# Moving five steps inside a block of local attention, and a layer norm's deviation into PSUM

## The chip, the cores and the metric

The kernel runs on the eight cores of one Trainium2 chip. Each core computes 256 of the 2048 tokens of the output, without exchange: it recomputes the older tokens that its own tokens need. The metric is the device time in microseconds of the slowest core. A core has five engines that run their own instruction queues in order: TensorE (PE, matmuls and transposes into the accumulator memory PSUM), VectorE (DVE), ScalarE (ACT), GpSimd (POOL) and SyncE (SP), which issues DMAs. They wait for each other only by semaphores. GpSimd reads and writes SBUF, here never PSUM.

## The reference, cut to what matters

```python
h = layernorm(x) * (1 + ca) + sa
x = x + ga * causal_attention(h)              # 16 heads over 2048 tokens
h = layernorm(x) * (1 + cb) + sb              # the entry norm of the local part
for i in range(6):                            # the local layers
    x = attn_layer(shift_tokens(x)) + x       # windows: a query sees 32 keys back, 16 heads of 64
    x = ffn_layer(shift_tokens(x)) + x
x_out = x_before + gb * h_after_the_layers

def attn_layer(x):                            # q, k normed per head, rotated, scaled
    sim  = q @ k.T * 8, masked outside the window
    attn = softmax(sim)
    return (attn @ v) @ Wo

def ffn_layer(x):
    xn = (x - mean) / sqrt(var + 1e-5) * g + bln
    a, gate = split(xn @ W1 + b1)             # 2 x 341 columns
    return a * gelu(gate) @ W2 + b2
```

Everything is float32.

## The kernel before, in words

The program has three parts, one after the other: `causal_attention` (to about 479 us), `windowed_layers` (to about 1065 us) and `write_out`. The change touches only the second.

**Data.** Tokens lie along the free dimension, features on the 128 partitions: `xa` (two buffers, by parity of the layer) and `xb` hold x with the shift built in, since the upper 64 partitions are written one column further on. So every write of x is two instructions, one for each half of the partitions, and, if it covers a certain column, a third one of a single column (`finish_x`, L1539), which zeroes it on the first core.

**Phases and blocks.** Each of the six layers is cut into an older and a newer span of tokens (`s` = 0, 1), and each span into two halves of the heads (`g` = 0, 1). That makes 24 phases. A phase is cut into one to three blocks of 60 to 94 queries, 50 blocks in all, and a block handles 8 heads at once. Queries and keys of a phase are made by its stream, in four tiles: project (matmul), square (ScalarE), squares (matmul that sums them), logarithm and exponential (ScalarE), products with rotation tables (`parts`, VectorE, L1557), their sum (`rot`, GpSimd, L1247) and rescale (VectorE, L1565).

**A block's own steps** are: scores (mask and 32 small matmuls), max (VectorE: maximum L1574, then subtraction L1578), values (matmul, copied by ScalarE), exp (ScalarE, L1293), divide (VectorE sums L1584 and inverts L1588, GpSimd multiplies all probabilities L1256), turn 0 and turn 1 (four transposes each on TensorE L1438, each copied to SBUF by ScalarE L1318, both through the same PSUM bank) and weigh (attention times values, copied by ScalarE L1310). When the last block of a phase is weighed, its output projection follows, and after g = 1 the feed-forward pieces of that span: mean, variance, normalise, three gates, gelu, product, down.

**The order** is written out by a planner, `layers_steps`, as one list. Every engine goes through the same list and issues its own share of each step, so the list sets each queue's order. A block has five places, 0 to 4. The block's own steps are put at fixed places; the turns and the weighing belong to the one or two blocks before. Behind each place `fill` adds the due steps of the streams (by what is left of the phase) and one piece of the feed-forward list. With the weighing at place 1, the output comes at place 1, mean at 2, variance at 3, normalise at 4, the gates at 0, 1, 2 of the next block, gelu at 3, product at 4, nothing at 0, down at 1. If no matmul step lies between turn 0 and turn 1, an `idle` step is put there: ten small filler matmuls (L1353). Such a block is called light in what follows; one with gates a gate block; one with stream steps a stream block.

**The norm.** Mean: TensorE averages over the partitions, VectorE subtracts (`center`, L1605), ScalarE squares. Variance: TensorE averages, ScalarE takes the logarithm (L1331, from PSUM to the SBUF tile `rstd_l`) and the exponential of minus half (L1333, in place). Normalise: VectorE multiplies `center` by it (L1614, in place), then writes `xn` (L1624) for the gates. The entry norm (`None` in the step list) has no layer; its tiles are three `parts` buffers, and it ends in the two halves of `xa[0]` (L1618) instead of `xn`.

**PSUM banks.** Two banks, 2 and 3, take turns for all side uses: squares, values, mean, variance, output, down. TensorE waits on `side_free` for the use two back. Pair banks 0 and 1 do the same for project and gate; where a span is wider than 256 columns a gate needs both banks.

**Fillers.** `keep_busy` and `fill` issue matmuls of no use ahead of some waits of TensorE (L1348, L1353); ahead of the first projection there are 66.

Of the kernel before, what the change touches and what calls it, by code (L numbers as in the profile page):

```python
# [920 lines left out]
def ffn_pieces(l, s):  # L921
    return [[("mean", l, s)], [("variance", l, s)], [("normalise", l, s)],
            *([("gate", l, s, m)] for m in range(len(HID_TILES))), [("gelu", l, s)], [("product", l, s)], [], [("down", l, s)]]
# [5 lines left out]
def layers_steps():  # L929
# [7 lines left out]
    def turn(half):  # L937
        nonlocal turned
        if half and [step[0] for step in steps if step[0] in PE_KINDS][-1] == "turn":
            steps.append(("idle", turned))  # L940
        steps.append(("turn", turned, half))
        turned += half
# [36 lines left out]
    for j, (p, k) in enumerate(ITEMS2):  # L979
        l, s, g = PHASES[p]  # L980
        if k == 0 and l + 1 < DEPTH:
            steps += [("tables", l + 1, 2 * (2 * s + g) + f) for f in range(2)]
        for place in range(SLOTS):
            if place == 0:
                steps += [("scores", j), ("max", j), ("values", j)]
            elif place == 1:
                if weighed < j - 1:
                    weigh()
                steps.append(("exp", j))
            elif place == 2 and turned < j:  # L990
                turn(0)
            elif place == 3:
                steps.append(("divide", j))
                if turned < j:
                    turn(1)
            fill(slots(p) - SLOTS * k - place)
        while SLOTS * (k + 1) == slots(p) and p + 1 < len(PHASES) and streams[p + 1]:

            if not may_stream(p + 1) and not ffn:
                if turned <= j:  # L1000
                    turn(0)
                    turn(1)
                weigh()
            fill(0)
# [36 lines left out]
VALUES_SIDE = [n["side"] for n, step in STEPS2 if step[0] == "values"]  # L1041
PAIR_WIDTHS = [pair_width(*step) for n, step in STEPS2 if "pair" in counts_of(*step)]


def windowed_layers(nc, io, keep):

    with ExitStack() as ctx:
# [62 lines left out]
        normed, xn_ready = sem("normed"), sem("xn_ready")  # L1110
# [149 lines left out]
        def _(act):  # L1260
# [6 lines left out]
            for n, (kind, *args) in STEPS2:  # L1267
# [59 lines left out]
                elif kind == "variance":  # L1327
# [3 lines left out]
                    nc.scalar.activation(rstd[:, 0:w], side(use)[:, 0:w], ACT.Ln, bias=lncols[:, 0:1]).then_inc(side_free[use % 2], 1)  # L1331
                    act.wait_ge(side_free[use % 2], use // 2 + 1)
                    nc.scalar.activation(rstd[:, 0:w], rstd[:, 0:w], ACT.Exp, scale=-0.5).then_inc(rstd_ready, 1)  # L1333
# [182 lines left out]
        def _(v):  # L1516
# [28 lines left out]
            for n, (kind, *args) in STEPS2:  # L1545
# [63 lines left out]
                elif kind == "normalise":  # L1609
                    l, s = args  # L1610
                    c0, w = places(l, s)
                    center, _, rstd = norm_tiles(l)
                    v.wait_ge(rstd_ready, n["ln"] + 1)
                    nc.vector.tensor_tensor(center[:, 0:w], center[:, 0:w], rstd[:, 0:w], ALU.mult).then_inc(normed, 1)  # L1614
                    v.wait_ge(normed, n["ln"] + 1)
                    if l is None:
                        for rows, cols in both_halves(c0, w):
                            ins = nc.vector.tensor_scalar(xa[0][rows, cols], center[rows, 0:w], gates[rows, 2:3],  # L1618
                                                          gates[rows, 3:4], ALU.mult, ALU.add)
                        finish_x(ins, xa[0], c0, w, xa_ready)  # L1620
                        v.nop().then_inc(xn_ready, 1)
                        continue
                    wait_weights(v, ffn_in, FF_DMAS, l)
                    nc.vector.tensor_scalar(xn[:, 0:w], center[:, 0:w], ffcols[:, l % 2, 0:1], ffcols[:, l % 2, 1:2],  # L1624
                                            ALU.mult, ALU.add).then_inc(xn_ready, 1)
# [184 lines left out]
```

## Time and profile before

| | us |
|---|---|
| median of three runs | 1070.52 |
| lowest, highest | 1069.13, 1070.77 |
| the profiled execution | 1070.69 |
| its longest span (core 0) | 1068.9 |
| its shortest span (core 3) | 1058.0 |
| start of the local layers on core 0 | about 479.5 |

A span goes from the first to the last instruction of a core. The page of the profile is that of the slowest core. A row of a timeline gives start, duration, engine, line of the kernel, operation, output from inputs, shape and count, and in brackets how long the engine had been idle and for whom it waited. PE is TensorE's matmuls, PEld its weight loads. PEclk is the clock that TensorE was granted, 1.00 being 2.4 GHz and 0.50 being 1.2 GHz.

### The profile page before, as it was taken

Reading aid. Unit: us, or ns where it says so; the run is one execution under the profiler, and the core shown is the slowest. Engines: PE = TensorE matmul, PEld = TensorE weight load, DVE = VectorE, ACT = ScalarE, POOL = GpSimd, SP = SyncE. Lnnn points to the kernel's source line nnn. Section 1 sums busy time; section 2 is a strip of 40 time slices with the busy share of each in tenths; the row PEclk is TensorE's granted clock in tenths of the full one; section 3 lists DMA queues with packets and bytes.
Section 4 is the critical chain, followed back from the end, with each engine's and each line's share of the span. In section 5 each row is a group of like instructions: output and inputs, shape, how many; then the busy total and the mean of one; then the engine's idle time right before and its main releaser. Section 6 shows DMA issues by size and latency. Waiting matters only on the chain. (4 is left out here: it accounts for less than half of the span.)

```text
span 1068.9 us, 19813 instructions; the slowest of 8 cores (1058.0 to 1068.9 us)
## 1 busy us (share of the span) xinstructions
PE 978.9 (92%) x7220; PEld 652.2 (61%) x7220; DVE 775.7 (73%) x1135; ACT 518.1 (48%) x984; POOL 468.8 (44%) x409
## 2 busy tenths in 40 slices
PE   5779999998999999998898899999999999998997
PEld 2454445444544454456676677677777777777876
DVE  3776986699569957646775788688878877876663
ACT  3524434444534444443544556366665655664542
POOL 4123783378428843646342344333434434432310
PEclk9999999999999999998989999899999999999999
DMA  7147125413531354307000004000400400400000
GB/s 212 35 107 170 33 64 122 91 30 73 120 75 29 75 119 102 52 3 173 1 2 2 1 2 100 2 1 2 100 2 2 100 1 2 100 2 2 1 2 6
DMA packets 85071, 56.51 MB, mean 53 GB/s; under 512 B 57744, under 2 KB 67438, under 8 KB 84078
## 3 DMA queue, kind: packets, MB, share of 16 engines
q1 hardware_dynamic: 84592, 54.72, 22.8%
q8 instruction: 59, 0.97, 0.4%
q10 hardware_dynamic: 384, 0.52, 0.2%
q14 instruction: 36, 0.29, 0.1%
HBM read 23.63 MB, written 0.13 MB: 22 GB/s over the span
## 5 line engine op out<-in xcount | busy, mean ns | idle before, releaser
L494 ACT ACTIVATE pt<-ps 128x460 f32<-128x460 f32 (+3 forms) x256 | 126.9, 519 | 202.5 <-PE ps L645 147.0
L412 POOL TENSOR_TENSOR keysum<-pt,keysum 128x460 f32<-128x460 f32 (+3 forms) x148 | 174.0, 1175 | 104.6 <-ACT pt L494 91.5
L792 DVE TENSOR_REDUCE mpart<-ps 128x1 f32<-128x1024 f32 (+3 forms) x128 | 139.9, 1118 | 59.6 <-PE ps L617 39.9
L1256 POOL TENSOR_TENSOR probs<-probs,rden_l 86x944 f32<-86x944 f32 (+4 forms) x50 | 87.6, 1751 | 207.5 <-DVE rden_l L1588 207.5
L1247 POOL TENSOR_TENSOR rot<-parts 128x344 f32<-128x344 f32 (+6 forms) x96 | 89.5, 937 | 142.4 <-DVE parts L1557 142.2
L644 PE MATMUL ps<-qx,kx 128*128 128x460 f32 (+3 forms) x256 | 119.6, 467 | 14.1 <-ACT pt L494 9.8
L663 PE MATMUL ps<-pt,vv 128*64 128x460 f32 (+3 forms) x512 | 110.5, 543 | 0.0
L1421 PE MATMUL ps<-qk 32*86 32x118 f32 (+4 forms) x1600 | 103.5, 267 | 4.7
L1421 PEld LDWEIGHTS ps<-qk 32*86 32x86 f32 (+4 forms) x1600 | 82.7, 148 | 32.9 <-issue 17.9
L644 PEld LDWEIGHTS ps<-qx,kx 128*128 128x128 f32 x256 | 48.9, 191 | 76.4 <-issue 62.0
L1376 PE MATMUL ps<-xa,shared_a 128*128 128x204 f32 (+13 forms) x384 | 81.8, 345 | 12.1 <-DVE parts L1557 4.9
L645 PE MATMUL ps<-qm,km 128*128 128x460 f32 (+3 forms) x256 | 91.9, 359 | 0.0
L1299 ACT ACTIVATE vb<-ps 118x512 f32<-118x512 f32 (+4 forms) x50 | 29.9, 597 | 121.2 <-PE ps L1395 121.1
L1386 PE MATMUL ps<-square,headones 128*128 128x204 f32 (+13 forms) x384 | 82.3, 338 | 3.7 <-ACT square L1273 2.2
L1376 PEld LDWEIGHTS ps<-xa,shared_a 128*128 128x128 f32 x384 | 62.7, 196 | 26.8 <-issue 11.7
L811 DVE TENSOR_TENSOR keysum<-pt,keysum 128x460 f32<-128x460 f32 (+2 forms) x76 | 66.9, 880 | 8.8 <-ACT pt L494 7.5
L1386 PEld LDWEIGHTS ps<-square,headones 128*128 128x128 f32 x384 | 62.2, 191 | 14.3 <-ACT square L1273 11.2
L1557 DVE TENSOR_TENSOR parts<-ps,shared_b 128x344 f32<-128x344 f32 (+7 forms) x96 | 49.1, 560 | 28.7 <-ACT square L1273 23.7
L1574 DVE TENSOR_REDUCE negmax<-ps 86x8 f32<-86x944 f32 (+4 forms) x50 | 54.9, 1098 | 20.7 <-PE ps L1421 20.6
L1565 DVE SCALAR_TENSOR_TENSOR qk<-rnorm,rot 128x344 f32<-128x344 f32 (+6 forms) x96 | 69.1, 748 | 0.2 <-DVE xb L1539 0.2
L617 PE MATMUL ps<-kx,qx 64*128 64x512 f32 x128 | 60.6, 488 | 7.8 <-DVE parts L773 3.8
L1273 ACT ACTIVATE square<-ps 128x344 f32<-128x344 f32 (+6 forms) x96 | 46.1, 480 | 32.4 <-PE ps L1376 31.8
(170 smaller groups left out, 1911.2 us busy)
## 6 DMA issues: line engine op xcount, KB each, us to landing
kx<-shared_a SPq DMA_DIRECT2D x48, 128.0 KB, 2.4
km<-shared_a SPq DMA_DIRECT2D x48, 128.0 KB, 2.4
kx<-shared_b SPq DMA_DIRECT2D x24, 256.0 KB, 3.4
shared_a<-in_Wqkv SPq DMA_DIRECT2D x24, 256.0 KB, 6.3
qx<-shared_c SPq DMA_DIRECT2D x64, 64.0 KB, 2.0
wv_l<-in_Wqkv SPq DMA_DIRECT2D x6, 512.0 KB, 6.0
wo_l<-in_Wo SPq DMA_DIRECT2D x6, 512.0 KB, 5.7
qm<-shared_c SPq DMA_DIRECT2D x32, 64.0 KB, 2.8
```

The lines of the kernel that those rows point to most:

```text
L412: nc.gpsimd.tensor_tensor(out, new, old, ALU.mult if first else ALU.add).then_inc(summed[False], 1)
L494: nc.scalar.activation(pt[:, (KB * n + kb) % PT_BUFFERS, q], score_bank(x)[:, q], ACT.Exp, scale=DH ** -0.5).then_inc(pt_ready, 1)
L644: nc.tensor.matmul(bank[:, q0:CH], kx[u][:, keys], qx[u][:, q0:CH], start=True, stop=False)
L645: mm = nc.tensor.matmul(bank[:, q0:CH], km[u][:, keys], qm[u][:, q0:CH], start=False, stop=not own)
L663: nc.tensor.matmul(out_bank(h)[DH * half:DH * half + DH, q], vv[:, b, h % GROUP, :], pt[:, (KB * h + b) % PT_BUFFERS, q], start=b < 2, sto ...
L792: nc.vector.tensor_reduce(mpart[:, h % 2, i, k:k + 1], slot(n)[:, 0:k1 - k0], AX.X, ALU.max)\
L1247: nc.gpsimd.tensor_tensor(rot[:, u, :, 0:cols], parts[:, u, 0, :, 0:cols], parts[:, u, 1, ::-1, 0:cols], ALU.add).then_inc(added, 1)
L1256: nc.gpsimd.tensor_tensor(buf, buf, rden[0:queries, j % 2, :].unsqueeze(2) .to_broadcast([queries, HEADS_AT_ONCE, keys]), ALU.mult).then_i ...
L1376: mm = nc.tensor.matmul(halves(use)[:, f, :], wqk[:, l % 2, i % 2 * 2 + f, quad:quad + P], xa[l % 2][:, c0:c0 + cols], start=True, stop=True)
L1386: mm = nc.tensor.matmul(side(n["side"])[:, 0:cols], headones[:], square[:, tile_no(p, i) % TILE_BUFFERS, f, 0:cols], start=f == 0, stop=f ...
L1421: mm = nc.tensor.matmul(banks[0:queries, r, b, d, 0:keys], qk[row:row + HALF, p % PHASE_BUFFERS, 2 * d, f, q0:q0 + queries], qk[row:row + ...
L1565: nc.vector.scalar_tensor_tensor(out=qk[:, p % PHASE_BUFFERS, i, :, 0:cols], in0=rnorm[:, tile_no(p, i) % TILE_BUFFERS, 0:cols].unsqueeze( ...
```

## The change

The planner gives other places: the exponential goes from place 1 to place 2, behind turn 0; turn 0 stays at 2 and turn 1 at 3; the divide step goes from place 3 to place 4. The weighing stays at place 1. Of the feed-forward list, gate 1 goes one place later, gate 2 shares the next with gelu, and the list keeps its length. The orders of VectorE and GpSimd change only by the divide step and by gates 1 and 2; the order of ScalarE by the exponential; that of TensorE by gates 1 and 2.

In the norm the exponential now writes into the variance's own PSUM bank, VectorE multiplies with `center` into the same place, and `xn` (at the entry `xa`) is made from there. The bank is released when that is done, and no longer by the logarithm.

```diff
 def ffn_pieces(l, s):
     return [[("mean", l, s)], [("variance", l, s)], [("normalise", l, s)],
-            *([("gate", l, s, m)] for m in range(len(HID_TILES))), [("gelu", l, s)], [("product", l, s)], [], [("down", l, s)]]
+            [("gate", l, s, 0)], [], [("gate", l, s, 1)], [("gate", l, s, 2), ("gelu", l, s)], [("product", l, s)], [], [("down", l, s)]]
...
             if place == 0:
                 steps += [("scores", j), ("max", j), ("values", j)]
-            elif place == 1:
-                if weighed < j - 1:
-                    weigh()
+            elif place == 1 and weighed < j - 1:
+                weigh()
+            elif place == 2:
+                if turned < j:
+                    turn(0)
                 steps.append(("exp", j))
-            elif place == 2 and turned < j:
-                turn(0)
-            elif place == 3:
+            elif place == 3 and turned < j:
+                turn(1)
+            elif place == 4:
                 steps.append(("divide", j))
-                if turned < j:
-                    turn(1)
...
-                    nc.scalar.activation(rstd[:, 0:w], side(use)[:, 0:w], ACT.Ln, bias=lncols[:, 0:1]).then_inc(side_free[use % 2], 1)
-                    act.wait_ge(side_free[use % 2], use // 2 + 1)
-                    nc.scalar.activation(rstd[:, 0:w], rstd[:, 0:w], ACT.Exp, scale=-0.5).then_inc(rstd_ready, 1)
+                    nc.scalar.activation(rstd[:, 0:w], side(use)[:, 0:w], ACT.Ln, bias=lncols[:, 0:1]).then_inc(rstd_logged, 1)
+                    act.wait_ge(rstd_logged, n["ln"] + 1)
+                    nc.scalar.activation(side(use)[:, 0:w], rstd[:, 0:w], ACT.Exp, scale=-0.5).then_inc(rstd_ready, 1)
...
-                    nc.vector.tensor_tensor(center[:, 0:w], center[:, 0:w], rstd[:, 0:w], ALU.mult).then_inc(normed, 1)
+                    scaled = side(use)[:, 0:w]
+                    nc.vector.tensor_tensor(scaled, center[:, 0:w], scaled, ALU.mult).then_inc(normed, 1)
                     v.wait_ge(normed, n["ln"] + 1)
                     if l is None:
                         for rows, cols in both_halves(c0, w):
-                            ins = nc.vector.tensor_scalar(xa[0][rows, cols], center[rows, 0:w], gates[rows, 2:3],
+                            ins = nc.vector.tensor_scalar(xa[0][rows, cols], scaled[rows, :], gates[rows, 2:3],
                                                           gates[rows, 3:4], ALU.mult, ALU.add)
                         finish_x(ins, xa[0], c0, w, xa_ready)
+                        v.wait_ge(xa_ready, 1)
+                        v.nop().then_inc(side_free[use % 2], 1)
                         v.nop().then_inc(xn_ready, 1)
                         continue
...
-                    nc.vector.tensor_scalar(xn[:, 0:w], center[:, 0:w], ffcols[:, l % 2, 0:1], ffcols[:, l % 2, 1:2],
-                                            ALU.mult, ALU.add).then_inc(xn_ready, 1)
+                    nc.vector.tensor_scalar(xn[:, 0:w], scaled, ffcols[:, l % 2, 0:1], ffcols[:, l % 2, 1:2],
+                                            ALU.mult, ALU.add).then_inc(side_free[use % 2], 1)
+                    v.wait_ge(side_free[use % 2], use // 2 + 1)
+                    v.nop().then_inc(xn_ready, 1)
```

## Rows read from the trace of the kernel before

**Rows 1.** Spans and mean granted clock, cores 0 and 3.
```profile
core 0: 1068.9 us, clock 0.980
...
core 3: 1058.0 us, clock 0.993
```

**Rows 2.** Stretch table of core 0: length, busy us of each engine, PEclk.
```profile
860.00:900.00 40.00, 37.99 (x383) 29.22 (x382) 31.09 (x58) 23.52 (x51) 15.15 (x16) 1.00 0.01 1
```

**Rows 3.** TensorE's waits from 492 us: us in all, times, longest.
```profile
PE ps L1438 <- ACT probsT L1318: 5.9, 10, 1.0
...
PE ps L1376 <- issue: 4.4, 1, 4.4
PE ps L1499 <- DVE hidden L1632: 2.5, 6, 0.9
...
PE ps L1386 <- ACT square L1273: 2.2, 6, 1.1
...
PE ps L1499 <- DVE xn L1624: 1.4, 2, 0.9
...
PE ps L1438 <- POOL probs L1256: 0.3, 1, 0.3
```

**Rows 4.** Timeline of the entry, 480 to 498 us, and one bias pass.
```profile
481.68 0.66 DVE L1605 TENSOR_TENSOR parts<-x1T,ps 128x480 f32<-128x480 f32 x1 [0.86 <-POOL hidden L1227]
...
485.52 1.20 DVE L1614 TENSOR_TENSOR parts<-parts 128x480 f32<-128x480 f32 x1 [3.18 <-ACT parts L1333]
486.75 5.16 DVE L1618 TENSOR_SCALAR xa<-parts,gates 64x480 f32<-64x480 f32 x2
487.63 4.02 POOL L1233 CAST maskqb<-probs 96x4608 bf16<-96x4608 f32 x1
491.95 0.21 DVE L1539 TENSOR_SCALAR xa<-xa,edge 64x1 f32<-64x1 f32 x1
492.26 3.99 PE L1376 MATMUL ps<-xa,shared_a 128*128 128x258 f32 x8 [4.43 <-issue]
...
592.35 0.47 DVE L1632 TENSOR_SCALAR gelu<-ps,ffcols 128x258 f32<-128x258 f32 x1
```

**Rows 5.** Stretch table of core 0, behind the pause.
```profile
492.00:498.00 6.00, 5.74 (x13) 4.44 (x14) 2.42 (x5) 1.26 (x2) 1.10 (x1) 0.50 0.71 108
```

**Rows 6.** The multiply of the norms: shortest, median, longest ns; one instance.
```profile
L1614 DVE TENSOR_TENSOR center<-center,rstd_l x12: 339/1538/1817, 588.1 to 1056.5; 128x172 f32<-128x172 f32 x6, 128x258 f32<-128x258 f32 x1, 128x222 f32<-128x222 f32 x1, 128x188 f32<-128x188 f32 x1
...
735.89 1.86 POOL L1256 TENSOR_TENSOR probs<-probs,rden_l 94x1008 f32<-94x1008 f32 x1 [4.85 <-DVE rden_l L1588]
736.14 1.82 DVE L1614 TENSOR_TENSOR center<-center,rstd_l 128x172 f32<-128x172 f32 x1 [0.32 <-ACT rstd_l L1333]
```

**Rows 7.** Timeline of a light block, 567 to 570 us.
```profile
567.28 0.51 PE L1438 MATMUL ps<-ident,probs 86*118 86x86 f32 x4
...
567.95 0.99 ACT L1293 ACTIVATE probs<-probs 86x944 f32<-86x944 f32 x1
568.85 0.44 ACT L1318 ACTIVATE probsT<-ps 118x344 f32<-118x344 f32 x1
...
569.34 0.51 PE L1438 MATMUL ps<-ident,probs 86*118 86x86 f32 x4 [0.98 <-ACT probsT L1318]
```

**Rows 8.** Timeline: division and next transposes, gate and stream block.
```profile
788.02 1.76 POOL L1256 TENSOR_TENSOR probs<-probs,rden_l 86x944 f32<-86x944 f32 x1 [5.35 <-DVE rden_l L1588]
...
788.78 1.61 DVE L1638 TENSOR_TENSOR hidden<-hidden,gelu 128x564 f32<-128x564 f32 x1 [0.84 <-ACT gelu L1339]
...
791.57 0.46 PE L1438 MATMUL ps<-ident,probs 86*118 86x86 f32 x4
...
935.57 2.01 POOL L1256 TENSOR_TENSOR probs<-probs,rden_l 86x944 f32<-86x944 f32 x1 [1.73 <-DVE rden_l L1588]
...
938.53 0.46 PE L1438 MATMUL ps<-ident,probs 86*118 86x86 f32 x4
```

**Rows 9.** Stretch table of core 0, behind a light block.
```profile
678.00:686.00 8.00, 7.91 (x62) 5.25 (x62) 3.12 (x4) 1.67 (x4) 1.76 (x1) 0.57 0.01 3
```

More of the change, by code:

```diff
@@ L1041 @@
 VALUES_SIDE = [n["side"] for n, step in STEPS2 if step[0] == "values"]
+VARIANCE_SIDE = [n["side"] for n, step in STEPS2 if step[0] == "variance"]
 PAIR_WIDTHS = [pair_width(*step) for n, step in STEPS2 if "pair" in counts_of(*step)]
@@ L1109, in windowed_layers @@
         center_ready, csquare_ready, rstd_ready = sem("center_ready"), sem("csquare_ready"), sem("rstd_ready")
-        normed, xn_ready = sem("normed"), sem("xn_ready")
+        rstd_logged, normed, xn_ready = sem("rstd_logged"), sem("normed"), sem("xn_ready")
         gelu_ready, hidden_ready, xa_ready = sem("gelu_ready"), sem("hidden_ready"), sem("xa_ready")
@@ L1611, in _ @@
                     c0, w = places(l, s)
-                    center, _, rstd = norm_tiles(l)
+                    center, use = norm_tiles(l)[0], VARIANCE_SIDE[n["ln"]]
                     v.wait_ge(rstd_ready, n["ln"] + 1)
-                    nc.vector.tensor_tensor(center[:, 0:w], center[:, 0:w], rstd[:, 0:w], ALU.mult).then_inc(normed, 1)
+                    scaled = side(use)[:, 0:w]
+                    nc.vector.tensor_tensor(scaled, center[:, 0:w], scaled, ALU.mult).then_inc(normed, 1)
                     v.wait_ge(normed, n["ln"] + 1)
```

## The prediction

> **What bounds the kernel now.** I read the spans and clocks of the cores first, then the page's busy shares, then the stretch table of the local layers, then TensorE's waits, and only then single moments. The eight cores do the same work; core 0 ends last at 1068.9 us and core 3 first at 1058.0, and the granted clock differs the same way, 0.980 against 0.993 [rows 1]. In the local layers, which run from about 480 us to the end, TensorE is busy 37.99 of 40 us while VectorE has 31.09 and ScalarE 23.52 [rows 2]. So TensorE's own queue sets the pace, and another engine's saving counts only where TensorE stands still for it. The table of its waits says where: 5.9 us for the copies of transposed probabilities (ten times, at most 1.0 each), 4.4 us once, put down to issue, 2.5 us on gate matmuls for the VectorE pass that empties their bank, 2.2 us for squares, 1.4 us for the normed tokens, and only 0.3 us for GpSimd's division [rows 3]. Almost all the change can give back is in that table, plus what the clock loses.
>
> The profiled execution took 1070.7 us, 1.8 more than its longest span; the median of the runs is 1070.5. I subtract from the first and then 0.2 for the median.
>
> **Part 1, the norm in PSUM, at the entry.** The 4.4 us wait is the start of the local layers. VectorE multiplies (L1614, 1.20 us), then writes the two halves of xa (L1618, 5.16 us for two), then one column (L1539, 0.21 us), and TensorE starts 0.1 us behind [rows 4]. The pair L1618 spans GpSimd's cast of 4.02 us and ends 0.26 us after it: the two engines exclude each other. A multiply with one operand in PSUM, L1605, did the same 480 columns in 0.66 us while GpSimd was writing tables, and a tensor_scalar out of PSUM, L1632, needed 0.47 us for 258 columns [rows 4]. For the xa halves, 480 columns out of PSUM, I estimate 0.66 us each, as L1605 for the same width, and take 1.3 for the two (bounds: twice 0.47, and the present 5.16). After the change L1614 reads one operand from PSUM and L1618 reads nothing else, so: 485.52 + 0.66 + 1.3 + 0.05 + 0.21 = 487.8, and TensorE starts at about 488.0 in place of 492.26. Its fillers end at 487.83 (492.26 less 4.43), so they don't cap this. **4.3 us.** The one-column L1539 still works in SBUF; should it be stopped by the cast until 491.65, 0.4 us are left. I don't expect that, as it moves one element. Writing a VectorE result to PSUM has no row in this trace; between nothing lost and as slow as L1614 now, 1.20 us, I take L1605's 0.66, the nearest form.
>
> The Trainium skill ("SBUF — State Buffer", SBUF: two separate sides) says that a VectorE instruction with two SBUF inputs, or in a two-port mode, and a GpSimd one lock each other out for a whole instruction; the entry rows agree, with the end 0.26 us behind the cast. Against the change speaks "VectorE: DVE Perf Modes" (Why PSUM operands drop a tier): a PSUM operand bars float32 from the double rate. By that rule, and L1632's time, the two would lose some 0.4 us together against an undisturbed run out of SBUF; no row here shows them undisturbed, so the sum stays.
>
> The clock: in 492 to 498 us, straight behind that pause, the granted clock is 0.50, the 1.2 GHz level [rows 5], where a steady stretch has 1.00, the 2.4 GHz level [rows 2]. The pause of 4.43 us is what stood ahead of the fall; without it I expect none. The bound is nothing, or half of the 5.74 us TensorE was busy, 2.9. Part of the matmul time is hidden beside VectorE's products and rescales, so I take **2.3 us**.
>
> **Part 2, the same two instructions in the twelve norms of the layers.** L1614 takes 339 ns at best and 1538 in the median, over widths of 86 to 258 columns [rows 6]. The instance at 736.14 starts inside GpSimd's division (735.89, 1.86 us) and ends 0.21 behind it [rows 6]. With an operand in PSUM I put it at its best, 0.34, and L1624 at no more than L1632's 0.47. That is some 1.2 us of VectorE for each of eleven. But in the steady blocks this lies beside scores and values matmuls: TensorE's waits for xn are two, 1.4 us in all [rows 3]. One of them, 0.9 us, is the norm whose gates follow with nothing between, and goes; the other is the last norm, where GpSimd rests and nothing changes. **0.9 us.** The Exp now written to PSUM I price as before, and the two added waits (for the logarithm, and the empty instruction that signals xn) at 0.05 us each, hidden but for those two norms. The side bank is now held from the variance matmul until xn is written, some 2 us longer. The next matmul that wants this very bank is two side uses on, the values of the block after next (in the other places the down step or squares), several us later: nothing.
>
> **Part 3, the exponential behind the first copy.** In a light block, TensorE transposes the first half at 567.28, runs ten fillers, and then waits 0.98 us, because ScalarE does the exponential (567.95, 0.99 us) ahead of the copy (568.85) [rows 7]. With the transposes' copy issued first it can start at 567.8 and end at 568.25, before the fillers are through. So the wait goes whole. The exponential moves to 568.25, 0.3 us later, and with it the sum and GpSimd's division. The ten waits make 5.9 us; one (a pause for keep-warm matmuls near the end) and the smallest stay, and where the division becomes the limit I count 0.4 back. Squares behind the exponential of block 1 give 1.1 of the 2.2 us. **5.8 us** together; the bounds are 0 and 8.1.
>
> **Part 4, the division one place later.** Sum, reciprocal and GpSimd's product now come behind the stream step of place 3: one rescale (0.7 us), or four products of parts (about 2 us), or in a gate block the last bias pass (0.8 us). This costs only if the first transpose of the next block then waits. In a gate block: division from 788.02 for 1.76 us, transposes at 791.57, a slack of 1.8 us [rows 8]. The last gate now comes after the second transposes, so the sum starts 0.8 us later, and as gelu's result is then already there, the hidden product follows the reciprocal at once and can take the port before GpSimd: another 0.7. Together 1.5 of 1.8. The hidden product itself, 1.61 us now beside the division [rows 8], would end some 0.8 us sooner, and the down matmuls wait for it, though TensorE is hardly there earlier. Net of both, I take a loss of **0.5 us** over the kernel (bounds: 5 lost, 2 won). In exchange the rescale no longer stands under a division.
>
> **Part 5, gates a place later.** Of the 2.5 us for emptied banks [rows 3] most is one wide norm (258 columns) whose gates share both banks; there the bias passes remain the chain. The narrow ones get a place between gate 0 and gate 2. **0.8 us.** Gelu needs gate 2's bias pass, now later, but ScalarE loads its table meanwhile.
>
> **Later falls of the clock.** Core 0 shows 0.57 over 678 to 686 us, 3.4 us of clock lost, right after a light block with such a pause [rows 9]. Closing the pauses should keep some of these off; on core 3 the mean is 0.993, so most of them are avoidable. I take **3.0 us**, out of 0 to 7.
>
> Sum: 4.3 + 2.3 + 0.9 + 5.8 - 0.5 + 0.8 + 3.0 = 16.6. 1070.7 - 16.6 - 0.2 = 1053.9, given as 1054.
>
> **Rivals.** (a) The clock falls stay or return at other places, as light stretches remain (fillers, transposes): 16.6 less 5.3 leaves 11.3, thus 1059. For it: core 3, with the same program and so the same pauses, has lost far less clock [rows 1], so the pauses alone don't decide. (b) PSUM doesn't free the multiply and the xa pair at entry (the column write is stopped, or writing PSUM is slow): parts 1 and 2 and the clock's 2.3 fall away: 1070.5 - 9.1 = 1061.4. Against: L1605's 0.66 beside GpSimd. (c) The order isn't worth anything since a light block is then paced by scores, maximum, exponential, sum, division, transposes: 5.8 and 0.8 go, 1060.5; with (a), 1065. (d) Slower: the division comes late in every block. It decides from 1.8 us of delay in gate blocks and from 1.0 in a tight stream block (division 935.57 for 2.01 us, transposes at 938.53 [rows 8]); each us beyond costs a us of TensorE in 48 blocks. To eat 16.6 us it must be 0.35 us beyond on average: 1071 and more; at 0.5 beyond, 1078. Against: VectorE is idle 9 of 40 us [rows 2], the present wait for it is 0.3 us [rows 3]. (e) The change does what it says in the order but the entry is then held by something else, as GpSimd's cast before its first addition at 491.65: worth 0.4 to 2 us, 1056.
>
> **Numbers.** Forecast case, 1049 to 1058: 0.55. (a) 0.14. (b) 0.06. (c) 0.10. (d) 0.05. (e) 0.10, inside or beside the forecast case's range. The range 1047 to 1063 leaves out (d) and the worse half of (b) with (c). A measurement of this kernel tells 0.2% (2 us) from no change: faster 0.93, same 0.02, slower 0.05.
>
> **What would show it.** The first projection of the local layers within 0.3 us behind the fillers, the xa pair at 1.3 to 1.4 us; no 0.50 stretch there; L1614's median under 0.45 us; TensorE's wait for probability copies under 1.5 us in sum; its wait for GpSimd's division not above 2 us. Wrong would be: xa still ending with the cast, or waits for the division of many us.

## The result: 1045.8 us, 24.8 us less than before

The changed kernel takes 1045.79 us in the median against 1070.64 us, a ratio of 0.9759 with a 95% interval of 0.9736 to 0.9781. Forecast were 1054 in a range of 1047 to 1063: the direction is right, but the gain is half as large again as the 16.6 us of my sum, and the time lies 1.2 us under the range. Ratios in this document leave out disturbed executions, in which the cores of a die show a lower granted clock and the time is longer; medians are over all executions.

All cores end between 1038.1 and 1043.0 us. The cores' ends and clocks, where [rows 1] had 1068.9 at 0.980 and 1058.0 at 0.993:

```profile
core 0: 1043.0 us, clock 0.993
...
core 3: 1038.7 us, clock 0.998
```

The stretch table of core 0 after (columns as in [rows 2]: length, busy us of PE, PEld, DVE, ACT and POOL, granted clock, DMA share, GB/s) shows a granted clock of 1.00 around the start of the projections, where [rows 5] had 0.50, and a TensorE that is busier in a steady stretch than in [rows 2]:

```profile
488.00:494.00 6.00, 5.49 (x52) 4.45 (x50) 3.97 (x7) 1.87 (x4) 5.77 (x5) 1.00 0.98 181
...
860.00:900.00 40.00, 38.54 (x388) 29.70 (x388) 30.29 (x60) 24.66 (x54) 15.80 (x17) 1.00 0.10 16
```

TensorE's waits in the local layers after (engine, line, waited for: us in all, times, longest), beside [rows 3]. Copies of transposed probabilities go from 5.9 to 1.9 us, the issue wait from 4.4 to 0.3, emptied gate banks from 2.5 to 1.1; the wait for GpSimd's division rises from 0.3 to 1.0. The 0.6 at L1631 is the wait for the tokens of the last norm:

```profile
PE ps L1377 <- DVE parts L1558: 4.0, 12, 0.6
...
PE ps L1439 <- ACT probsT L1319: 1.9, 7, 0.4
PE ps L1387 <- ACT square L1274: 1.9, 5, 0.7
...
PE ps L1500 <- DVE hidden L1638: 1.1, 3, 0.7
PE ps L1439 <- POOL probs L1257: 1.0, 2, 0.5
PE ps L1377 <- DVE xa L1540: 0.8, 1, 0.8
...
PE ps L1500 <- DVEq L1631: 0.6, 1, 0.6
...
PE ps L1512 <- DVE hidden L1644: 0.5, 2, 0.3
...
PE ps L1377 <- issue: 0.3, 1, 0.3
```

The same table of before (from 492 us) has three more rows, which matter for the missed part of the gain. They are the projections' waits for emptied banks (`parts`) and for the new x, and the wait of the down matmuls for the hidden product. They go from 4.9 to 4.0, from 2.0 to 0.8 and from 1.1 to 0.5:

```profile
PE ps L1376 <- DVE parts L1557: 4.9, 12, 1.2
...
PE ps L1376 <- DVE xa L1539: 2.0, 4, 0.6
...
PE ps L1511 <- DVE hidden L1638: 1.1, 4, 0.4
```

The entry after, on core 0 (timeline: start, us, engine, line). The multiply takes 0.66 us and the pair of xa 1.57; the pair now ends 3.3 us ahead of the cast beside it (489.33 + 4.02), not behind it as in [rows 4]. The column write ends at 490.26, and TensorE follows:

```profile
487.13 0.57 ACT L1334 ACTIVATE ps<-parts 128x480 f32<-128x480 f32 x1
487.74 0.66 DVE L1616 TENSOR_TENSOR ps<-parts,ps 128x480 f32<-128x480 f32 x1 [3.16 <-ACT ps L1334]
488.44 1.57 DVE L1620 TENSOR_SCALAR xa<-ps,gates 64x480 f32<-64x480 f32 x2
489.33 4.02 POOL L1234 CAST maskqb<-probs 96x4608 bf16<-96x4608 f32 x1
...
490.05 0.21 DVE L1540 TENSOR_SCALAR xa<-xa,edge 64x1 f32<-64x1 f32 x1
...
490.36 2.09 PE L1377 MATMUL ps<-xa,shared_a 128*128 128x258 f32 x8 [0.27 <-issue]
```

A light block after, core 0, as [rows 7]: the copy at 560.24 stands ahead of the exponential at 560.60, and the second transposes follow the fillers without the 0.98 us of wait:

```profile
559.69 0.51 PE L1439 MATMUL ps<-ident,probs 86*118 86x86 f32 x4
...
560.24 0.46 ACT L1319 ACTIVATE probsT<-ps 118x344 f32<-118x344 f32 x1
560.60 0.98 ACT L1294 ACTIVATE probs<-probs 86x944 f32<-86x944 f32 x1
...
560.75 0.51 PE L1439 MATMUL ps<-ident,probs 86*118 86x86 f32 x4
```

**Where the time went.** I cut the local layers of all eight cores at the first score matmul of each of the 50 blocks, and took for every block the shortest of the eight cores. That leaves a fall of the clock out wherever at least one core is spared it: what remains is order and waits. (Block 49 runs to the end and holds a fall there on every core of every kernel, so its differences under 0.4 us say little.) In the table "entry" runs from the centring of x (L1606, before L1605) to the first projection, "first stream" from there to block 0; the last line is what core 0 lost ahead of all this.

| core 0, us | before | after | shorter by | forecast |
|---|---|---|---|---|
| entry | 10.58 | 6.43 | 4.15 | 4.3 |
| first stream (clock) | 14.01 | 11.62 | 2.4 | 2.3 |
| 50 blocks, undisturbed | 554.50 | 540.53 | 14.0 | 7.0 (0.9 + 5.8 - 0.5 + 0.8) |
| falls of the clock in the blocks | | | 7.7 | 3.0 |
| global layer ahead of them, chance | | | -2.3 | 0 |

The sum is the 25.9 us between the two spans. Two terms are right, the other two are half of what was measured or less: 7.0 us are missing in the blocks and 4.7 in the falls. The last line hid 2.3 of that. It is chance: the code up to the centring is the same in every kernel here, and the centring starts on core 0 anywhere from 477.9 to 483.9 us in their traces.

By blocks, the 14.0 are: the light blocks 3.9 (0.99 each in 5 and 6, 0.91 in 16, 0.79 in 44, 0.34 in 2, nothing in 4 and 14, -0.14 in 49) and block 1 0.5, less 1.0 in blocks 3 and 46; block 45, where the gates follow their norm with nothing between, 1.15; seven long blocks behind a gate block (9, 19, 23, 27, 31, 35, 43) 4.1; the ten gate blocks 3.2, of which 8, 22, 26, 30, 34 and 42 have 2.6; six short stream blocks (20, 24, 28, 32, 36, 40) 1.35; the rest 0.7.

### The profile page after: what moved, and what is told of

It reads as the page before. It is cut to its first block and busy times, and to the rows that moved or that the text cites. A ratio compares the mean times of both kernels' runs of the same rounds, so it can differ in the third digit from the quotient of the medians.

```text
span 1043.0 us, 19826 instructions; the slowest of 8 cores (1038.1 to 1043.0 us)
## 1 busy us (share of the span) xinstructions
PE 963.5 (92%) x7220; PEld 643.6 (62%) x7220; DVE 755.4 (72%) x1135; ACT 517.9 (50%) x984; POOL 471.2 (45%) x409
## 5 line engine op out<-in xcount | busy, mean ns | idle before, releaser
L1257 POOL TENSOR_TENSOR probs<-probs,rden_l 86x944 f32<-86x944 f32 (+4 forms) x50 | 90.3, 1806 | 176.7 <-DVE rden_l L1589 176.7
L644 PE MATMUL ps<-qx,kx 128*128 128x460 f32 (+3 forms) x256 | 119.5, 467 | 16.5 <-ACT pt L494 12.2
L1422 PE MATMUL ps<-qk 32*86 32x118 f32 (+4 forms) x1600 | 101.4, 264 | 4.7
L1377 PE MATMUL ps<-xa,shared_a 128*128 128x204 f32 (+13 forms) x384 | 78.7, 336 | 5.4 <-DVE parts L1558 4.0
L1377 PEld LDWEIGHTS ps<-xa,shared_a 128*128 128x128 f32 x384 | 60.3, 190 | 18.6 <-DVE parts L1558 8.2
L1319 ACT ACTIVATE probsT<-ps 118x344 f32<-118x344 f32 (+4 forms) x100 | 43.8, 438 | 47.0 <-PE ps L1439 46.8
```

The source lines that it names most:

```text
L644: nc.tensor.matmul(bank[:, q0:CH], kx[u][:, keys], qx[u][:, q0:CH], start=True, stop=False)
L1257: nc.gpsimd.tensor_tensor(buf, buf, rden[0:queries, j % 2, :].unsqueeze(2) .to_broadcast([queries, HEADS_AT_ONCE, keys]), ALU.mult).then_i ...
L1377: mm = nc.tensor.matmul(halves(use)[:, f, :], wqk[:, l % 2, i % 2 * 2 + f, quad:quad + P], xa[l % 2][:, c0:c0 + cols], start=True, stop=True)
L1422: mm = nc.tensor.matmul(banks[0:queries, r, b, d, 0:keys], qk[row:row + HALF, p % PHASE_BUFFERS, 2 * d, f, q0:q0 + queries], qk[row:row + ...
```

## Experiments

Twelve kernels. Letters of theories in the quoted texts belong to those texts; mine are told in words. "Blocks" is the undisturbed sum described above, as a difference to before; in e4 and e5 all eight cores show a fall in block 3, and the number in brackets is without its 1.6 us.

| kernel | us | blocks shorter by |
|---|---|---|
| changed kernel | 1045.8 | 14.0 |
| e1 order only | 1059.7 (best 1051.2) | 12.5 |
| e2 norm only | 1064.4 (best 1056.0) | 2.9 |
| e3 before, more fillers | 1065.9 | -1.8 |
| e4 changed, no fillers in light blocks | 1055.5 | 12.2 (13.9) |
| e5 changed, old exponential | 1063.9 (one run) | 0.4 (2.0) |
| e6, e9 changed, old division | 1041.8 (one run); 1044.2 | 13.7 |
| e7 changed, old gates | 1051.3 (best of two) | 8.6 |
| e8 before, no lock by GpSimd | 1056.7 (one run) | 5.7 |
| e10 division old in 17 blocks | 1042.0 | 15.3 |
| e11 fewer fillers | 1039.4 | 18.0 |
| e12 e10 and e11 | 1039.4 | 19.4 |

### The order alone, the norm alone

e1 is the changed kernel with the norm's deviation and product back in SBUF:

```diff
-nc.scalar.activation(side(use)[:, 0:w], rstd[:, 0:w], ACT.Exp, scale=-0.5).then_inc(rstd_ready, 1)
+nc.scalar.activation(rstd[:, 0:w], rstd[:, 0:w], ACT.Exp, scale=-0.5).then_inc(rstd_ready, 1)
...
-nc.vector.tensor_tensor(scaled, center[:, 0:w], scaled, ALU.mult).then_inc(normed, 1)
+nc.vector.tensor_tensor(center[:, 0:w], center[:, 0:w], rstd[:, 0:w], ALU.mult).then_inc(normed, 1)
```

> Only the order is changed (exponential, division, gates at their new places); the norm stays in SBUF as before, at the entry and in the layers. Theory A (the gain has three separate sources: entry about 6.2 us, order about 14 us, later clock falls about 5 us on the slowest cores): the first projection still waits 4.4 us and the clock falls behind it, the blocks behind it are together 11 to 14 us shorter than before on a core without clock falls, TensorE's wait for the probability copies drops from 5.9 to about 2, and the later clock falls are gone: some 1052 us. Rival B (most of the block gain is the norm's relief of VectorE, not the order): the blocks are only 6 to 8 us shorter, 1058 us or more.

e2 is before with the norm in PSUM and nothing else, so the changed kernel with the old order:

```diff
-            [("gate", l, s, 0)], [], [("gate", l, s, 1)], [("gate", l, s, 2), ("gelu", l, s)], [("product", l, s)], [], [("down", l, s)]]
+            *([("gate", l, s, m)] for m in range(len(HID_TILES))), [("gelu", l, s)], [("product", l, s)], [], [("down", l, s)]]
```

> Only the norm is changed (deviation and scaled tokens in PSUM, entry and layers); exponential, division and gates stay at their old places. Theory A: projection 4.2 us earlier, scores of block 0 another 1.9 us closer to it, the blocks behind only 1 to 2 us shorter, the pauses in light blocks of 1.0 us still there and with them the later clock falls: some 1062 to 1063 us. Rival B: the blocks get 6 to 8 us shorter, 1057 us.

Measured: e1 has a ratio of 0.9801 (0.9707 to 0.9895), e2 0.9895 (0.9789 to 1.0002), so in time alone e2 isn't clear of no change; the readings are from the blocks. The order gives 12.5 of the 14.0 us of blocks; beside the changed kernel e1 lacks 1.15 in block 45, where the norm's multiply runs beside a division (1.64 us in e1, 0.34 in e8 without it), and 0.4 in block 8. The norm alone gives 2.9 in the blocks, so the two overlap by 1.4. In e2 the entry is 6.43 us and the first stream 11.62, on all cores: these two terms belong to the norm. It keeps falls of the clock at 558, 667 and 937 us on core 0; with the new order as well, none is left there. The order alone doesn't remove them all, as I had expected: e1 has five falls of 3.4 us, at 539 to 542 us on four cores and at 665 on one.

In e1 not every core kept the wait at entry. Core 0, with all operands in SBUF, does as in [rows 4]:

```profile
484.78 1.21 DVE L1617 TENSOR_TENSOR parts<-parts 128x480 f32<-128x480 f32 x1 [3.19 <-ACT parts L1336]
486.02 5.16 DVE L1621 TENSOR_SCALAR xa<-parts,gates 64x480 f32<-64x480 f32 x2
486.50 0.45 POOL L1234 CAST identb<-ident 128x128 bf16<-128x128 f32 x1
486.90 4.02 POOL L1236 CAST maskqb<-probs 96x4608 bf16<-96x4608 f32 x1
```

Core 4 of the same execution:

```profile
484.57 0.66 DVE L1617 TENSOR_TENSOR parts<-parts 128x480 f32<-128x480 f32 x1 [3.18 <-ACT parts L1336]
485.27 1.60 DVE L1621 TENSOR_SCALAR xa<-parts,gates 64x480 f32<-64x480 f32 x2
...
486.97 4.02 POOL L1236 CAST maskqb<-probs 96x4608 bf16<-96x4608 f32 x1
```

There the multiply takes 0.66 and not 1.21 us, so the pair ends at 486.87, 0.10 before the cast begins. The multiply itself is the race. On core 4 it starts 0.02 us ahead of one of GpSimd's table writes (484.57 against 484.59), on core 0 together with one (484.78). What follows is decided by it: on core 0 the second half of xa starts at 486.82, inside GpSimd's small cast (486.50, 0.45 us), and has to let the large one (486.90) through as well, though that starts 0.08 us later. Core 6 does the same. On both the entry takes 6.49 us and the clock doesn't fall. PSUM doesn't make the instructions faster than an undisturbed run out of SBUF, 0.66 and 1.57 against 0.66 and 1.60: it takes the race away. The 0.4 us that I had set beside the sum as a possible loss to PSUM operands don't show. The Trainium skill ("SBUF — State Buffer", SBUF: two separate sides) says that whichever of the two engines starts first keeps the shared ports for its whole instruction. The multiply agrees with it on core 4, and on core 0, where the two start together, GpSimd has them.

### Do falls of the clock follow the pauses?

e3 is before with 138 fillers in place of 66 at the entry, and 24 in place of 10 between the transposes of a light block. e4 is the changed kernel with 0 in place of these 10.

```diff
-                            fill(pair_bank(use)[:, 0:P], 66 if p == 0 else 18)
+                            fill(pair_bank(use)[:, 0:P], 138 if p == 0 else 18)
...
-                    fill(side(n["side"])[:, 0:P], 10)
+                    fill(side(n["side"])[:, 0:P], 24)
```

> The kernel before with more filler matmuls only: 138 in place of 66 ahead of the first projection (they fill its 4.4 us wait), and 24 in place of 10 between the two transposes of a light block (they fill its 1.0 us wait). No wait gets shorter. If the clock falls come from these pauses (theory C), the granted clock stays at 1.00 in 492 to 498 us and behind the light blocks, scores of block 0 come 1.9 to 2.4 us closer to the first projection, and the time falls by 2 at the entry and by up to 7 on the cores with later falls: about 1062 us. If the falls have another cause (rival D), they stay and the time stays at 1070.

> The kernel after the change, without the ten filler matmuls between the two transposes of a light block; the pause is then idle, the copy that TensorE waits for is as early as before. Theory C (pauses in light blocks bring the clock down): clock falls of the 0.50 level come back behind some light blocks on most cores, each worth up to 3 us, 1048 to 1053 us. Rival D: no falls, and the time stays at 1045.8.

Measured: e3 1065.89 us, ratio 0.9931 (0.9896 to 0.9966). It still has the wait for xa but fills it, and the falls at the entry and at 541, 565 and 675 us are gone; what is left are one or two falls of 3.4 us from 885 us on, on seven cores. Behind the filled wait the first stream takes 11.6 us in place of 14.0, with no step moved: that term of the table is the clock's. e4 takes 1055.45 us, 9.7 more than the changed kernel. Stretch tables of core 0, e3 behind the entry and e4 behind its light blocks:

```profile
494.00:500.00 6.00, 5.76 (x26) 4.35 (x25) 3.94 (x7) 3.82 (x8) 2.31 (x2) 1.00 0.73 131
```

```profile
566.00:583.00 17.00, 16.31 (x102) 10.99 (x100) 5.81 (x8) 4.31 (x9) 2.86 (x3) 0.55 0.00 1
```

In e4 falls stand behind the light blocks on all eight cores, from 3.4 us to 17.1 us long, while its blocks, apart from block 3, in which no core is spared, are as long as the changed kernel's. What each lacks is 0.72 us of filler matmuls. The pause that this opens in the light block at 561 us on core 0 is 0.59 us. So light blocks with pauses of well under 1 us already stand ahead of falls to the 1.2 GHz level; filling them, by fillers or by better order, keeps most falls away. The rival, that falls come from the light work itself wherever it stands, is out for the light blocks up to 700 us: e3 and the changed kernel have the same light work there without them. Which property of a light block decides is not shown. The length of its pause alone doesn't: core 3 of before has pauses of 0.98 us and no fall between the entry and 1050 us, all cores of e4 have shorter ones and falls, and e4 takes away work and adds a pause at once. The Trainium skill ("TensorE: Matmul & The Clock Gate", Why this matters for your kernels) names long idle gaps of TensorE between bursts as what drops its throughput. The pauses here are short, and the falls come all the same; the measurement decides.

### One move at a time taken back

e5 puts the exponential back to place 1 (first diff), e6 and e9 the division to place 3 (second), e7 the gates, gelu and product (the diff of e2).

```diff
             elif place == 1:
                 if weighed < j - 1:
                     weigh()
+                steps.append(("exp", j))
             elif place == 2:
                 if turned < j:
                     turn(0)
-                steps.append(("exp", j))
```

```diff
             elif place == 3:
+                steps.append(("divide", j))
                 if turned < j:
                     turn(1)
-            elif place == 4:
-                steps.append(("divide", j))
```

> The kernel after the change, but the exponential back at place 1, ahead of the first turn. Theory A (what each move gives is a wait of its own): the five light blocks lose their 0.8 to 1.0 us again and block 1 its 0.5, in all some 5 us, and the clock falls behind the light blocks come back; gate blocks and the long stream blocks keep most of their gain. Rival E (the moves only work together): the whole gain of 12.5 us of the order goes.

> The kernel after the change, but the division step back at place 3. Theory F (the missed part of the gain is the hidden product that now takes the SBUF port before the division, and with it the maximum, the subtraction and the write of x that queue behind it on VectorE): the ten long blocks behind the gate blocks lose 0.3 to 0.8 us each again, some 4 to 5 us, the hidden product is back at 1.3 us or more, while the light blocks keep their gain. Rival G (the gates' later place gives it): these blocks stay as they are after the change.

> The kernel after the change, but the three gates and gelu back at their old places. Theory F: the gate blocks lose 0.2 to 0.7 us each again, some 2 to 3 us, since gate 2 waits for the bank; the long blocks behind keep theirs. Rival G: the long blocks lose theirs too, 6 to 7 us together.

Measured: without the exponential's move 13.5 of the 14.0 us go, of which 1.6 are the fall in block 3 that all cores have, so 11.9 by order; without the gates' 5.4, without the division's 0.3. The gates' move alone, without the exponential's, wasn't run. They don't add up to 14: one needs the other. The move of the exponential is worth more than the light blocks. In e5 a gate block (22, core 3) makes TensorE wait 0.80 us for the copy that stands behind the exponential; in the changed kernel that block has no wait above 0.1, before it had 0.14. It is so in nine of the ten gate blocks (0.30 to 0.89 us), and in block 2 the wait is 2.16:

```profile
735.17 1.03 ACT L1296 ACTIVATE probs<-probs 94x1008 f32<-94x1008 f32 x1
...
736.10 0.47 ACT L1321 ACTIVATE probsT<-ps 126x376 f32<-126x376 f32 x1
...
736.62 0.54 PE L1441 MATMUL ps<-ident,probs 94*126 94x94 f32 x4 [0.80 <-ACT probsT L1321]
```

With the new place for the third gate the second transposes come one gate earlier, and with the old place of the exponential they hit it. And e5 has its pauses back, and with them falls of 6.8 to 10.2 us at 533 to 537 us on seven cores and one of 3.4 on the eighth. e7, whose light blocks are as in the changed kernel, isn't free of falls either: six of 3.4 us on four cores.

In e5 the light blocks lose again what I had given to the exponential, 0.99 us each in blocks 5 and 6. In e7 the gain of the long blocks is gone (block 9: 0.00 in place of 0.85, block 19: 0.01 in place of 0.84). That pointed to the hidden product.

### What the product holds up

> The kernel before, with GpSimd's multiplication of the probabilities left out in the twelve blocks that hold a hidden product (it only waits and signals there). Theory F: with nothing on GpSimd the hidden product takes 0.6 to 1.0 us instead of 1.1 to 1.9, and the long blocks behind the gate blocks are 0.3 to 0.8 us shorter, as after the change, with no step moved; gate blocks and light blocks stay. Rival G: they stay too.

e8 is before without GpSimd's multiplication in the twelve blocks with a product, which leaves out their probabilities' division:

```diff
+                    if j in GATE_BLOCKS:
+                        gp.nop().then_inc(divided, 1)
+                        continue
```

Block 19 on core 3 before. The division holds the product (1.77 us); the maximum and the subtraction are queued behind it on VectorE, and behind them the write of xa (L1645); TensorE waits 0.22 us ahead of down, and 0.53 ahead of the projection:

```profile
690.91 1.76 POOL L1256 TENSOR_TENSOR probs<-probs,rden_l 86x944 f32<-86x944 f32 x1 [5.61 <-DVE rden_l L1588]
...
691.62 1.77 DVE L1638 TENSOR_TENSOR hidden<-hidden,gelu 128x666 f32<-128x666 f32 x1 [0.79 <-ACT gelu L1339]
...
693.31 1.12 DVE L1574 TENSOR_REDUCE negmax<-ps 86x8 f32<-86x944 f32 x1
...
693.53 1.36 PE L1511 MATMUL ps<-hidden,w 128*128 128x222 f32 x6 [0.22 <-DVE hidden L1638]
694.47 1.14 DVE L1578 TENSOR_TENSOR probs<-ps,negmax 86x944 f32<-86x944 f32 x1
...
695.52 0.90 DVE L1645 SCALAR_TENSOR_TENSOR xa<-ps,ffcols,xb 64x222 f32<-64x222 f32 x2
...
696.72 1.09 PE L1376 MATMUL ps<-xa,shared_a 128*128 128x188 f32 x5 [0.53 <-DVE xa L1539]
```

The same block after. The reciprocal frees GpSimd and VectorE together, gelu is there already, and the product starts 0.16 us ahead of the division: it takes 0.80, and the division 2.26 us. xa is 0.84 us earlier within the block, and neither wait is there:

```profile
680.85 0.80 DVE L1644 TENSOR_TENSOR hidden<-hidden,gelu 128x666 f32<-128x666 f32 x1
681.01 2.26 POOL L1257 TENSOR_TENSOR probs<-probs,rden_l 86x944 f32<-86x944 f32 x1 [6.02 <-DVE rden_l L1589]
...
681.57 1.13 DVE L1575 TENSOR_REDUCE negmax<-ps 86x8 f32<-86x944 f32 x1
...
684.48 0.91 DVE L1651 SCALAR_TENSOR_TENSOR xa<-ps,ffcols,xb 64x222 f32<-64x222 f32 x2 [0.60 <-PE ps L1512]
...
685.69 0.90 PE L1377 MATMUL ps<-xa,shared_a 128*128 128x188 f32 x4
```

e8, with the old order and no division there:

```profile
690.92 0.85 DVE L1642 TENSOR_TENSOR hidden<-hidden,gelu 128x666 f32<-128x666 f32 x1 [0.79 <-ACT gelu L1343]
...
693.98 0.91 DVE L1649 SCALAR_TENSOR_TENSOR xa<-ps,ffcols,xb 64x222 f32<-64x222 f32 x2
...
695.19 1.09 PE L1380 MATMUL ps<-xa,shared_a 128*128 128x188 f32 x5
```

Its gains in the seven long blocks are 0.85, 0.84, 0.44, 0.76, 0.30, 0.56 and 0.29, those of the change 0.85, 0.84, 0.44, 0.76, 0.30, 0.56 and 0.37. In the first six, 3.75 us together, taking the lock away is worth the same, block by block, as getting in ahead of it. Block 43 is another matter, and the agreement there is chance: in the changed kernel the product starts 0.10 us behind the division, takes 2.06 us where it took 1.05 before, and TensorE waits 0.78 us for xa.

```profile
924.88 1.76 POOL L1257 TENSOR_TENSOR probs<-probs,rden_l 86x944 f32<-86x944 f32 x1 [4.89 <-DVE rden_l L1589]
...
924.98 2.06 DVE L1644 TENSOR_TENSOR hidden<-hidden,gelu 128x360 f32<-128x360 f32 x1 [0.18 <-ACT gelu L1340]
```

Its 0.37 us come from a wait of 1.21 us for `parts` that is gone. In e5 the product wins there, by 0.06 us, takes 0.53, and the block is 1.39 us shorter than before. The gate blocks gain nothing in e8; theirs is the new order's and the norm's.

### Is the division's move worth anything, and is there a better kernel?

e9 is e6 timed in five rounds. e10 has the division at place 3 up to block 16 and at place 4 behind. e11 is the changed kernel without two groups of 36 fillers in stream (5, 0). e12 joins both.

```diff
e10:
+                if j <= 16:
+                    steps.append(("divide", j))
...
-            elif place == 4:
+            elif place == 4 and j > 16:
e11:
-                        if (l, s) in ((DEPTH - 1, 0), (DEPTH - 2, 1)):
+                        if (l, s) == (DEPTH - 2, 1):
-                    if l == DEPTH - 1 or (l, s) == (DEPTH - 2, 1):
+                    if (l, s) in ((DEPTH - 1, 1), (DEPTH - 2, 1)):
```

> The changed kernel with the division back at place 3; its one run so far showed 1041.8 us, 4.0 under the changed kernel's median, while its local layers without clock losses take 558.9 us against 558.6. Theory P (the places of the division add up to nothing: blocks 1, 2 and 16 are 0.46, 0.51 and 0.34 us shorter with the old place, blocks 35, 43 and 47 are 0.33, 0.50 and 0.45 longer): the median of many runs is within 2 us of 1045.8, and the 4.0 were chance of one run. Rival Q (the old place saves clock falls or slots that the block lengths don't show): 1042 again, with at least two clock falls fewer per core.

> The changed kernel with the division at place 3 for the first 17 blocks and at place 4 behind them, so each place where its blocks were shorter. Theory P: blocks 1, 2 and 16 are 0.46, 0.51 and 0.34 us shorter, block 19 as in the changed kernel: undisturbed blocks 1.3 us shorter in sum, 1044.5 us. Rival Q: if the old place as such saves 4 us, this has part of it, 1043.

> The changed kernel without the two groups of 36 keep-warm matmuls ahead of the first gate and of the down step in the first stream of the last layer. In the trace of the changed kernel the hidden product of that stream ends at 4.11 us in the last block, and the down matmuls start at 7.57, behind 36 such matmuls that take 2.17 us. Theory R (now that the product is early they are pure length): the last block is 2.0 to 2.2 us shorter, block 45 by 0 to 0.8, 1043.3 us. Rival S (they keep the clock up): the pause before the gates brings a fall of 3.4 to 6.8 us at 1.2 GHz behind block 45 on most cores and eats 1 to 3 us: 1044.5 to 1046.

> Both: division at place 3 for the first 17 blocks, and the two groups of keep-warm matmuls left out. By theories P and R the gains add: blocks 3.3 to 4.1 us shorter than those of the changed kernel, 1042.0 us. By rival S at most 1.3 us remain: 1044.5.

Measured: e9 1044.21 us, ratio 0.9759 (0.9735 to 0.9782), the changed kernel's own. The one run of e6 at 1041.8 was chance, and the move of the division is worth nothing in sum: it gives 0.3 to 0.5 us in blocks 35, 43 and 47 and costs as much in blocks 1, 2 and 16. In e9 the product doesn't get in ahead. In block 19 on core 3 it starts 1.50 us behind the division, not 0.70 as before, since the last gate's bias passes now lie between, and is held only for the division's end: 0.97 us in place of 1.77. e10 1041.97 us, ratio 0.9738 (0.9715 to 0.9760): its blocks are 1.35 us shorter as expected, and in time its interval and the changed kernel's overlap. e11 1039.44 us, ratio 0.9710 (0.9687 to 0.9733), 5 us better than the changed kernel's 0.9759 (0.9736 to 0.9781). Of core 3, the fillers after and then, in e11, the down matmuls in their place:

```profile
1008.58 2.17 PE L1354 MATMUL ps<-filler 128*128 128x128 bf16 x36
...
1010.59 0.85 PE L1512 MATMUL ps<-hidden,w 128*128 128x86 f32 x6
```

```profile
1002.87 1.84 DVE L1644 TENSOR_TENSOR hidden<-hidden,gelu 128x258 f32<-128x258 f32 x1 [0.28 <-ACT gelu L1340]
...
1006.15 0.82 PE L1512 MATMUL ps<-hidden,w 128*128 128x86 f32 x6
```

In e11 hidden is written by 1004.71 and the down matmuls start 1.4 us later, behind other work only. Each group was 2.0 us of plain length: blocks 48 and 49 are 2.04 and 2.06 us shorter, and no core shows a fall there but the one at the end, which every kernel has. I had put the first group in block 45, where nothing changed; it stands in block 48. Nor are they pure length only "now": before, on core 3, hidden was written by 1025.22 and the 36 fillers ran from 1027.74, ahead of down at 1029.75. e12 has 1039.42 us, ratio 0.9713 (0.9689 to 0.9736): the 1.3 us that its blocks are shorter than e11's doesn't reach the time. e11 beats both kernels; e12 beats before, and its interval touches the changed kernel's.

## Why the prediction was wrong in size

**Part 1, entry: right.** 4.15 us against 4.3. The multiply took the 0.66 that I took from the nearest form, the pair 1.57 in place of 1.3 (that sign, 1.3 to 1.4, was missed), the column write its 0.21 beside the cast. Clock behind it: 2.4 against 2.3, and the fall is gone on all cores.

**Part 2, norms of the layers: right, and a little small.** The norm whose gates follow with nothing between is in block 45 and gave 1.15 for 0.9; the last norm, in block 49, gave nothing, as said (TensorE's wait there is 0.61 us after and 0.50 before). Not foreseen were 0.05 to 0.4 us each in eleven gate and long blocks, 2.0 in all in e2, that I had taken to lie beside scores and values.

**Part 3, exponential: the right mechanism, 1.4 us too much for its blocks.** The light blocks and block 1 gave 4.4 of the 5.8 us, and blocks 3 and 46 took 1.0 back. The waits for copies ended at 1.9 us and not under 1.5, as seven stream blocks now have one of 0.2 to 0.4 each. In block 3 the later exponential holds a square that TensorE then awaits for 0.71 us. I counted squares only as a gain. The six short stream blocks gave 1.35 us net that I didn't list; in e5 they gave nothing, so it is the exponential's.

**Part 4, the step that failed.** I saw it: the product first, the division locked behind it, the product 0.8 us sooner. I then priced it by one reader, down, "though TensorE is hardly there earlier", at a net loss of 0.5 us. The product's successors on its own engine were left out: maximum, subtraction, and the write of xa, for which the next projection waits. That is 3.75 us in six blocks (9, 19, 23, 27, 31, 35), and the term has the wrong sign. The waits of TensorE that it ends, for xa (2.0 us) and for the product (1.1), stood in the same table as [rows 3], and I left them out of the sum. I also looked for it in the wrong move. By e7 and e9 it isn't the division's place that brings it: without the gates' move nothing of the 3.75 is left, without the division's 3.0. The division's own place is worth 0.3 us, not -0.5.

**Part 5, gates: right in its own place.** The ten gate blocks gave 3.2 us, of which 2.45 stand in e7 too, so the gates' move has 0.75 of them, for 0.8 forecast. The rest is the norm's (1.26 in e2) and the exponential's, which part 3 had counted in the light blocks only. What the gates' move is worth beyond, it is worth through the product.

**Later falls, the second term that was mis-sized: 3.0 forecast, 7.7 measured on core 0**, beyond my upper end of 7. I held core 3 against the pauses as cause. But every core is given the same pauses and not the same falls: in before core 0 has 17 us of the lower level between 540 and 1040 us, core 3 none. The slowest core sets the time, so the time pays the worst draw of eight. With the pauses filled few draw: after, seven of the eight cores have no fall between the entry and 1030 us, and the eighth one of 3.4. This is one profiled execution of each kernel; why core 3 was spared before stays open.

Of the rivals, (a) had its opposite: the falls don't return. (b), (c) and (e) didn't happen. (d), the late division, has its trace in 0.7 us more wait for GpSimd and no more.

## What to carry to other kernels

When an instruction ends earlier, price everything queued behind it on its own engine, and who waits for that, not only its own reader. Price moves of one schedule together: here one undone cost 11.9 of 14.0 us, another 5.4. And on many cores count a possible fall of the clock at the slowest core's share, and fill or remove even pauses under 1 us in stretches of light work; then test each group of fillers, as one that protects nothing is plain length (4 us of two groups here).

## What was not expected of the hardware

- The two engines' exclusion was decided by margins of 0.02 to 0.2 us, and fell out differently between cores of one execution (e1, cores 0 and 4: entry 10.6 against 6.5 us). Mostly the loser paid the winner's rest: the division behind the product took 2.26 in place of 1.76 us, the product behind the division 1.77 in place of 0.80. But with two GpSimd instructions close behind each other the loser paid for both: 4.36 us for a half of xa that takes 0.80.
- A write of one column in SBUF (0.21 us) isn't held by a cast of 4.02 us that runs beside it.
- ScalarE and VectorE write to PSUM no slower than to SBUF: the exponential of the entry 0.57 against 0.60 us (e1), the multiply 0.66 both ways.
- A fall can be long though TensorE works through it: in e4, core 0 stayed at 1.2 GHz for 17.1 us on end, busy in 16.31 of 17.
